# Group statistics alone ahead of the attention stage; x is loaded, normalised and split by row slabs inside it

## The diff under test

The preparation stage keeps the statistics of all four images and drops the normalising, splitting and storing of whole images, the two DRAM tensors and the spare slabs. Three images are loaded at once, in halves, and the raw weights keep memory of their own. Slabs 0 and 1 are normalised and split there, straight from the first image. In the attention stage, each later slab k is loaded from x as 32-bit rows into the one tile `x_rows`, during unit 2k - 5. In unit 2k - 4 ScalarE normalises it after window 1 and copies the high part after window 2, and VectorE subtracts the low part after window 3. GpSimd zeroes a border row for the first and last slab of an image. Steps for units 96 and 97 return at once on every engine. In the diff, "..." marks lines left out; the guards `if n >= UNITS` or `if m >= UNITS` stand in every function of a unit ahead.

```diff
-        y_hi_d = nc.dram_tensor("y_hi_d", (SLABS + 2, P, SLAB), F16, kind="Internal").ap()
...
+        gn = tile(mid, "gn", [P, B, 9], F32)
+        def slab_rows(k):
+            return (1 if k % ROWS == 0 else 0), (WS + 1 if k % ROWS == ROWS - 1 else WS + 2)
+        def inner(part, k):
+            r0, r1 = slab_rows(k)
+            return part[k % 2][:, r0:r1, 1:1 + W]
         def vec(n, p0=0, p1=P):
             return vecs[p0:p1, n:n + 1]
         with ExitStack() as ctx:
-            xb = [tile(ctx, f"xb{i}", [P, HW], F32) for i in range(2)]
...
-                    sp.dma_start(xb[b % 3][:], x[b].rearrange("c h w -> c (h w)")).then_inc(s_x[b % 3], 16)
...
-                load_x(2)
-                for b in range(B):
...
                     for i in range(2):
-                        sp.wait_ge(s_ylo, 2 * b + i + 1)
-                        rows_ = slice(b * ROWS + i * (ROWS // 2), b * ROWS + (i + 1) * (ROWS // 2))
-                        for part, dst in ((y_hi, y_hi_d), (y_lo, y_lo_d)):
-                            sp.dma_start(dst[rows_].rearrange("s c n -> c s n"),
-                                         ap(part[i], YH * WP, 0, P, 0, [[WS * WP, ROWS // 2], [1, SLAB]])
-                                         ).then_inc(s_stored[i], 16)
-                        if i == 1 and b + 3 < B:
-                            load_x(b + 3)
-                for i in range(2):
-                    sp.wait_ge(s_stored[i], 32 * B)
+                        half = slice(i * (HW // 2), (i + 1) * (HW // 2))
+                        sp.dma_start(xb[b % 3][:, half], x[b].rearrange("c h w -> c (h w)")[:, half]).then_inc(s_x[2 * b + i], 16)
+                for b in range(3):
+                    load_x(b)
+                sp.wait_ge(s_ylo, 2)
+                load_x(3)
...
-                    act.wait_ge(s_coef, b + 1)
-                    rows_ = image(b, i * YR, YR if i == 0 else H - YR)
-                    act.activation(rows_, rows_, ACT.Identity, bias=gn[:, b, 8:9], scale=gn[:, b, 7:8]).then_inc(s_nrm, 1)
-                def y_hi_part(b, i):
-                    act.wait_ge(s_nrm, 2 * b + i + 1)
+                def normalise_first():
+                    act.wait_ge(s_coef, 1)
+                    rows_ = xb[0][:, 0:FIRST * W]
+                    act.activation(rows_, rows_, ACT.Identity, bias=gn[:, 0, 8:9], scale=gn[:, 0, 7:8]).then_inc(s_nrm, 1)
+                    act.wait_ge(s_nrm, 1)
                     act.wait_ge(s_zero, BORDERS)
-                    if b:
-                        act.wait_ge(s_stored[i], 32 * b)
-                    act.activation(inner(y_hi, i), image(b, i * (H - YR), YR), ACT.Copy).then_inc(s_yhi, 1)
+                    for k in range(2):
+                        act.activation(inner(slab_hi, k), first_rows(k), ACT.Copy).then_inc(s_yhi, 1)
                 for dst, src in loads:
                     act.dma_start(dst, src).then_inc(s_w, 16)
                 root(0)
...
-                for i in range(2):
-                    norm(0, i)
-                    y_hi_part(0, i)
-                root(1)
-                for i in range(2):
-                    norm(1, i)
-                y_hi_part(1, 0)
-                root(2)
-                for i in range(2):
-                    norm(2, i)
-                y_hi_part(1, 1)
-                y_hi_part(2, 0)
-                root(3)
-                y_hi_part(2, 1)
-                for i in range(2):
-                    norm(3, i)
-                    y_hi_part(3, i)
+                for b in range(1, B):
+                    root(b)
...
@@ -383,18 +346,23 @@
                     ins.then_inc(s_dve, 1)
                     dve.wait_ge(s_dve, steps[0])
-                def coefficients(b):
-                    dve.wait_ge(s_x[b % 3], 16 * (b // 3 + 1))
+                def channel_moments(b):
                     g = [gn[:, b, n:n + 1] for n in range(9)]
                     for n in range(18):
-                        last = dve.bn_stats(stats[:, n, :], xb[b % 3][:, n * 512:(n + 1) * 512])
+                        if n % 9 == 0:
...
@@ -402,12 +370,12 @@
                     after(dve.reciprocal(g[7], g[6]))
                     dve.tensor_scalar(g[8], g[2], -1.0, g[7], ALU.mult, ALU.mult).then_inc(s_coef, 1)
-                def y_lo_part(b, i):
-                    dve.wait_ge(s_yhi, 2 * b + i + 1)
-                    dve.tensor_tensor(inner(y_lo, i), image(b, i * (H - YR), YR), inner(y_hi, i),
-                                      ALU.subtract).then_inc(s_ylo, 1)
+                channel_moments(0)
                 coefficients(0)
+                channel_moments(1)
+                for k in range(2):
+                    dve.wait_ge(s_yhi, k + 1)
+                    dve.tensor_tensor(inner(slab_lo, k), first_rows(k), inner(slab_hi, k), ALU.subtract).then_inc(s_ylo, 1)
                 dve.wait_ge(s_w, LOADED)
...
                 coefficients(1)
-                for half in range(2):
-                    y_lo_part(0, half)
+                channel_moments(3)
                 coefficients(2)
-                for half in range(2):
-                    y_lo_part(1, half)
                 coefficients(3)
-                for b in range(2, B):
-                    for half in range(2):
-                        y_lo_part(b, half)
...
             qblk2 = [[tile(ctx, f"qblk2{s}{g}", [P, FOUR, 2, UN], F16) for g in range(2)] for s in range(2)]
-            slab_hi = [tile(ctx, f"slab_hi{i}", [P, WS + 2, WP], F16) for i in range(2)]
-            slab_lo = [tile(ctx, f"slab_lo{i}", [P, WS + 2, WP], F16) for i in range(2)]
+            x_rows = tile(ctx, "x_rows", [P, WS + 2, W], F32)
             yw_hi = [tile(ctx, f"yw_hi{i}", [P, UW, PIX], F16) for i in range(2)]
...
             def _(sp):
-                def load(row, i):
-                    for part, src in ((slab_hi, y_hi_d), (slab_lo, y_lo_d)):
-                        sp.dma_start(part[i][:].rearrange("p a b -> p (a b)"),
-                                     src[bass.ds(row, 1)].rearrange("s c n -> (s c) n")).then_inc(s_slab[i], 16)
+                def load(k):
+                    if k > 2:
+                        sp.wait_ge(s_slo, k - 2)
+                    (b, j), (r0, r1) = divmod(k, ROWS), slab_rows(k)
+                    sp.dma_start(x_rows[:, r0:r1].rearrange("p a b -> p (a b)"),
+                                 x[b, :, WS * j - 1 + r0:WS * j - 1 + r1].rearrange("c h w -> c (h w)")).then_inc(s_slab, 16)
...
                         copy_hi_queries(u + 2, s + 2)
+                        if s % 2 and (u + 5) // 2 < SLABS:
+                            load((u + 5) // 2)
                         if s % 2 == 0:
                             if s:
                                 store_values(b, j, 0, u)
                             elif before:
                                 store_values(*before, 1, u)
-                            sp.wait_ge(s_proj, 7 * (u + 2))
-                            load(2 * t + i + 2, i)
                             sp.wait_ge(s_loc, u + 2)
...
@@ -671,6 +647,8 @@
                 def project(n, s, g):
+                    if n >= UNITS:
+                        return
...
@@ -786,14 +768,15 @@
                     u, m, n = STEP * t + s, STEP * t + s + 1, STEP * t + s + 2
-                    slab_ready(t, s + 2)
...
                         if w == 3 and past(u):
-                            pe.wait_ge(s_max, 6 * m + 4)
+                            if m < UNITS:
+                                pe.wait_ge(s_max, 6 * m + 4)
+                            else:
+                                pe.wait_ge(s_ote, 2 * u - 1)
                             pe.wait_ge(s_norm, 2 * u)
...
                         if w == 3 and past(u):
-                            pe.wait_ge(s_max, 6 * m + 4)
+                            if m < UNITS:
+                                pe.wait_ge(s_max, 6 * m + 4)
+                            else:
+                                pe.wait_ge(s_ote, 2 * u - 1)
                             pe.wait_ge(s_norm, 2 * u)
...
+                def split_rows(k, w):
+                    (b, _), (r0, r1) = divmod(k, ROWS), slab_rows(k)
+                    rows_ = x_rows[:, r0:r1]
+                    if w == 1:
+                        act.wait_ge(s_slab, 16 * (k - 1))
+                        act.activation(rows_, rows_, ACT.Identity, bias=gn[:, b, 8:9], scale=gn[:, b, 7:8]).then_inc(s_snorm, 1)
+                    if w == 2:
+                        act.wait_ge(s_snorm, k - 1)
+                        act.wait_ge(s_proj, 7 * (2 * k - 2))
+                        act.activation(inner(slab_hi, k), rows_, ACT.Copy).then_inc(s_shi, 1)
...
                 def unit(t, s):
                     u, n = STEP * t + s, STEP * t + s + 2
                     for w in range(UW):
                         hi_parts(n, s + 2, w)
                         weights(u, w)
+                        if s % 2 == 0 and u + 4 < UNITS:
```

(102 more changed lines are left out.)

45 lines of the change are left out of this document (15 added, 30 removed).

## The computation

```python
m = jnp.mean(g, axis=(2, 3, 4), keepdims=True)      # g = x in 32 groups
s = jnp.var(g, axis=(2, 3, 4), keepdims=True)
y = ((g - m) / jnp.sqrt(s + eps)).reshape(v.shape)
local = _bn(_conv(y, w_local2, 0), bn2_s, bn2_b) + _bn(_conv(y, w_local1, 1), bn1_s, bn1_b)
qkv = _conv(y, w_qkv, 0)                            # then cut into 8 x 8 windows
dots = jnp.einsum('wnid,wnjd->wnij', q, k) * scale
attn = jax.nn.softmax(dots + bias[None], axis=-1)
out = jnp.einsum('wnij,wnjd->wnid', attn, v)
out = ax + ay + local                               # ax, ay: mean pools of the attention output
out = _conv(jnp.pad(out, ...), w_dw, (ws - 1) // 2, groups=C)
out = _conv(_bn(out, bnp_s, bnp_b), w_pw, 0)
x = x + out
x = x + _L1_conv_ref(_gn(x), ...)                   # a dynamic 3 x 3 convolution and a static one, fused
```

## Baseline

| What | us |
|---|---|
| median of 3 runs | 2866.7 (2864.6 to 2869.44) |
| profiled execution | 2867.72, span 2865.9 |
| TensorE busy in the span | 2550.4 (89%) |
| VectorE busy | 2097.7 (73%) |
| ScalarE busy | 1585.5 (55%) |
| GpSimd busy | 949.5 (33%) |
| DMA | 129 GB/s in the mean |

### One profiled run, no edit

The page is one execution under the profiler, slowest core; times in us unless marked ns, Lnnn a source line. Parts: engine busy times, 40 slices in busy tenths (PEclk is TensorE's granted clock), DMA queues, the critical chain, the costliest instruction groups (busy, mean ns, idle before and its releaser), DMA issues. The chain is left out here.

```text
span 2865.9 us, 75327 instructions
## 1 busy us (share of the span) xinstructions
PE 2550.4 (89%) x29719; PEld 1471.8 (51%) x29719; DVE 2097.7 (73%) x3714; ACT 1585.5 (55%) x2916; POOL 949.5 (33%) x890
## 2 busy tenths in 40 slices
PE   1029999999999999999999999959999967999999
PEld 1015555555555555555555555524444433555555
DVE  5747777777777777777777777779999946656541
ACT  3525666666666666666666666635555534434331
POOL 2014444444444444444444444422322321000000
PEclk9999999999999999999999999979999987999999
DMA  7743444444444444444444444476767643343411
GB/s 247 280 161 91 117 114 111 110 110 116 117 123 116 110 110 118 115 112 110 110 114 117 120 122 110 110 167 173 184 174 179 169 141 124 101 144 107 122 44 45
DMA packets 288432, 370.38 MB, mean 129 GB/s; under 512 B 177889, under 2 KB 254625, under 8 KB 287073
## 3 DMA queue, kind: packets, MB, share of 16 engines
q1 hardware_dynamic: 283152, 362.25, 48.2%
q10 hardware_dynamic: 4560, 2.48, 0.4%
q0 software_dynamic: 384, 1.00, 0.1%
HBM read 140.88 MB, written 100.59 MB: 84 GB/s over the span
## 5 line engine op out<-in xcount | busy, mean ns | idle before, releaser
L922 POOL TENSOR_TENSOR p_lo<-p,p_hi 128x512 f16<-128x512 f32 x576 | 678.4, 1178 | 901.3 <-ACT p_hi L869 648.7
L868 ACT ACTIVATE p<-ps 128x512 f32<-128x512 f32 x576 | 344.6, 598 | 137.8 <-PE ps L756 135.1
L989 DVE TENSOR_REDUCE mx<-ps 128x8 f32<-128x512 f32 x582 | 392.4, 689 | 15.4 <-PE ps L725 6.4
L869 ACT ACTIVATE p_hi<-ps 128x512 f16<-128x512 f32 x576 | 341.6, 593 | 0.0
L969 DVE TENSOR_TENSOR v_lo<-ps_p,v_hi 64x192 f16<-64x192 f32 x392 | 146.4, 373 | 206.0 <-ACT v_hi L858 200.3
L668 PE MATMUL ps_l<-slab_hi,wl_hi 128*128 128x384 f16 x882 | 294.0, 333 | 0.0
L1480 PE MATMUL ps_c<-z_hi,w_hi 128*128 128x384 f16 (+1 forms) x864 | 283.2, 328 | 11.6 <-DVE z_lo L1672 11.6
L669 PE MATMUL ps_l<-slab_lo,wl_hi 128*128 128x384 f16 x882 | 292.9, 332 | 0.0
L670 PE MATMUL ps_l<-slab_hi,wl_lo 128*128 128x384 f16 x882 | 292.9, 332 | 0.0
L1482 PE MATMUL ps_c<-z_hi,w_lo 128*128 128x384 f16 (+1 forms) x864 | 282.7, 327 | 0.0
L1481 PE MATMUL ps_c<-z_lo,w_hi 128*128 128x384 f16 (+1 forms) x864 | 282.7, 327 | 0.0
(11 more groups left out here) (182 smaller groups left out, 6113.6 us busy)
## 6 DMA issues: line engine op xcount, KB each, us to landing
qblk<-qblk SPq DMA_DIRECT2D x194, 384.0 KB, 5.2
kz_hi<-k_hi SPq DMA_DIRECT2D x194, 96.0 KB, 2.6
xb<-in_x SPq DMA_DIRECT2D x4, 4608.0 KB, 16.3
local_d<-loc SPq DMA_DIRECT2D x48, 384.0 KB, 5.1
attn_d<-o_t SPq DMA_DIRECT2D x48, 384.0 KB, 5.6
o_in<-attn_d SPq DMA_DIRECT2D x128, 144.0 KB, 4.1
l_in<-local_d SPq DMA_DIRECT2D x128, 144.0 KB, 4.0
taps<-in_bands SPq DMA_DIRECT2D x32, 576.0 KB, 5.4
```

Of the source, the lines that this page charges most:

```text
L868: act.activation(p32[w % SLOTS][:], ps_2[w % 2][:], ACT.Exp)
L869: act.activation(p_hi[w % SLOTS][:], ps_2[w % 2][:], ACT.Exp).then_inc(s_exp, 1)
L922: pool.tensor_tensor(p_lo[w % SLOTS][:], p32[w % SLOTS][:], p_hi[w % SLOTS][:], ALU.subtract).then_inc(s_plo, 1)
L989: dve.tensor_reduce(mx[:, w * HALF:(w + 1) * HALF], ps_1[w % 2][:].rearrange("p (h j) -> p h j", h=HALF), AX.X, ALU.max).then_inc(s_max, 1)
```

## Forecast, written ahead of the run

It took VectorE to bound the time ahead of the attention stage, with TensorE nearly full inside it. Terms: 2866.7 - 62 (preparation) + 9 (splits) - 14 (end) = 2799.7 us; predicted 2800 us, range 2780 to 2826 us.

## Measured

New time over old: 0.9766, so faster.

| | before | after |
|---|---|---|
| median | 2867.7 us (4 runs, 2864.6 to 2869.44) | 2801.0 us (4 runs, 2798.1 to 2801.47) |
| ratio | | 0.9766, 95% interval 0.9749 to 0.9783 |
| profiled span | 2865.9 us | 2799.7 us |

A forecast was written before the change was run, and what follows sets the result against it.

The forecast's parts named there:

- The prediction's opening: Ahead of the attention stage, VectorE sets the time: weight work 35.7 to 59.5 us, then splits and stores until 161.3 us.
- The start of the sum: Preparation: image 0 and its coefficients still end near 35 us, since ScalarE first issues the weight loads.
- The rest of the sum for the preparation: VectorE after the coefficients: moments 12.3 us, low parts 2.1, weights 23.8, moments 24.6, aggregations and coefficients about 9; ends near 108.
- the 62 us: Preparation: the saving claimed, as the next stage begins near 110 us instead of 172.
- The splits inside the attention stage: Attention stage: 46 slabs add 125 us of work, nearly all in gaps; 0.2 us a slab reaches TensorE, 9 us back.
- The end of the stage: End of the attention stage: projections, convolution and maxima of two units that do not exist go, saving 14 us.
- The way to a slower kernel: Attention stage: in-order ScalarE delays high parts, TensorE waits for all 125 us added, 2916 us; chance of slower 0.03.

## Afterwards

### Why the prediction was right

It forecast 2800 us, and 2801.0 us was measured. The direction and the mechanism, a preparation without the alternation of splits and stores, were right; that the sum came out so close is luck, since the errors of its terms cancelled: the preparation gave 5.4 us less than forecast and the end of the stage 1.7 us less, while the stage between lost 2.7 us where 9 were counted.

**Main cause.** Of 66.2 us, 56.6 us come from the preparation, whose successor starts at 115.6 us instead of 172.1. Before, whole images were normalised and split by ScalarE and VectorE, stored, and overwritten in the same two tiles. That made two chains of nearly equal length, the work of VectorE and ScalarE and the transfers, which also waited for each other: ScalarE stood 21.3 us for stores before it could overwrite a tile, VectorE 20.2 us for ScalarE. With the splitting cut to one column in 96 and all bytes still stored, the next stage started at 152.7 us; with a sixth of the slabs stored and all the splitting, at 157.7 us; with both reductions, at 114.4 us. Each alone gave 19.4 and 14.5 us, both together 57.7. The change takes away both, so it got 56.6 us. That this is so near 57.7 is chance: the kernel after loses 16.5 us at its start (below), and the one with both reductions still waits for stores, 4.88 us at its end among them. The prediction's opening, that VectorE sets the time there, was half of it: in the kernel before VectorE was busy for 12.5 us of the 20 from 100 to 120 us, and the DMA engines for 0.98 of that time, in the windows view:

```profile
100.00:120.00 20.00, 0.00 (x0) 0.00 (x0) 12.53 (x11) 12.92 (x4) 0.00 (x0) 1.00 0.98 374
```

By that reading a change that took out only the engines' work would have looked as good as this one, and it gave 19.4 us. The Trainium skill says in "DMA: Bandwidth & Descriptors", section "Issuing engines are not separate DMA queues", that transfers from all engines run on the same 16 DMA engines and interleave; by that rule stores and image loads share one rate. The trace agrees: with the splitting cut short in the kernel before, the DMA engines were full from 80 to 100 us at 387 GB/s with an image load and stores together, and at 375 GB/s from 120 to 140 us with stores alone.

**The start of the sum.** The prediction took it that the first coefficients stay at 35 us, because ScalarE issues its weight loads first. The order was right, the time not: they came at 51.5 us. Three images were now issued beside the weights instead of one, and ScalarE's issues of weight loads went slower (the last at 49.3 us instead of 32.9); VectorE waited 27.02 us for the root of one variance, which ScalarE takes only after its last issue. With one of the three images held back until the weights had landed, the last issue fell back to 39.0 us and the kernel to 2789.8 us. This is the step that failed, and it cost 16.5 us.

**The rest of the sum for the preparation** was too long by 9 us: from the coefficients to the end it took 62.9 us where 71.8 were counted. Statistics of one image took 10.8 us, not 12.3, since 18 instructions of 0.68 us start 0.60 us apart; the aggregations and coefficients took 6.2 us and not 9; the weights 22.3 and not 23.8. With 16.5 us of late start, 9 us of shorter work and 2.2 us that the forecast had added in rounding and for the change of stage and that were not needed, the 62 us came out as 56.6.

**The splits inside the attention stage** were priced at 9 us and cost nothing in the steady loop: 93 units took 1594.9 us against 1595.5 before, and cutting the splits to one column of 96 left them at 1594.9. The size of the added work was underrated (the low part took 1.90 us, not 1.03, and the normalisation 1.19 us), and it still fitted: ScalarE had stood idle for 37.4 us per 21 units before the queries' high part alone, and this shrank to 21.7. The stage did lose 3.1 us, in its first unit, where TensorE's granted clock was 0.62 for nine microseconds instead of 1.00. At the low clock this unit took 18.2 us with whole splits, 17.3 with short ones and 17.2 to 17.4 with none; at the full clock 15.4 us with whole splits and 15.0 with none. So 2.2 to 2.8 us go with the clock and 0.4 to 1.0 us with the split. The low clock came also in the kernel before with nothing but the guards added, which change no step ahead of this unit, so it is not the work of the change. What sets the moment at which the clock rises stays open.

**The end of the stage** was priced at 14 us and gave 12.3; with nothing added but the early returns for the two units that do not exist, the kernel before took 2853.3 us, and its last value store came 12.0 us sooner.

**The way to a slower kernel**, that every added microsecond of ScalarE and VectorE reaches TensorE, would have needed a unit without gaps; the same 93 units show that it did not happen.

### What to carry to other kernels

When a stage alternates computing and storing, ask of each chain alone how long it would be: VectorE 76% busy and the DMA engines 80% busy (59.5 to 161.3 us before) were both close to setting the end, and relieving one alone gave a quarter (the stores) or a third (the splits) of what both gave. Work moved into the steady loop is priced from the idle time of the engine just where it is put, not by a toll per step. Loads started early are not free: here they delayed what another engine issued meanwhile, and the first result that waited behind those issues.

### What the runs showed of the hardware

VectorE's low part of a slab took 1.05 and 1.15 us in the preparation, with GpSimd idle, and 1.90 us in the attention stage. The timelines of the kernel after, and of the same kernel with the splits of the stage cut to one column of 96, show why, at the same place of the program:

```profile
729.37 1.15 POOL L938 TENSOR_TENSOR p_lo<-p,p_hi 128x512 f16<-128x512 f32 x1 [1.23 <-ACT p_hi L859]
729.65 1.90 DVE L1050 TENSOR_TENSOR slab_lo<-x_rows,slab_hi 128x960 f16<-128x960 f32 x1
```

```profile
727.71 1.16 POOL L938 TENSOR_TENSOR p_lo<-p,p_hi 128x512 f16<-128x512 f32 x1 [1.23 <-ACT p_hi L859]
727.98 0.95 DVE L1050 TENSOR_TENSOR slab_lo<-x_rows,slab_hi 128x10 f16<-128x10 f32 x1
```

GpSimd's subtraction ends at 730.52 us; VectorE's, begun at 729.65, ends 1.03 us after that, about what its elements take alone. With 10 elements it still lasts 0.95 us and ends 0.06 us after GpSimd's. One of the 46 short ones, in the same run, began 0.10 us before GpSimd's subtraction instead of after it, and took 0.21 us:

```profile
179.43 0.21 DVE L1050 TENSOR_TENSOR slab_lo<-x_rows,slab_hi 128x10 f16<-128x10 f32 x1
```

So where GpSimd's instruction was running, VectorE's waited for its end. The Trainium skill says so in "SBUF — State Buffer", section "SBUF: two separate sides": a VectorE operation with two inputs in SBUF and a GpSimd operation that reads SBUF exclude each other for the whole of an instruction. The trace agrees, with 0.87 us of waiting in 1.90. It cost no time here, as VectorE had room.

The issue of a transfer can hold the issuing engine for long: the same four issues of ScalarE (the identity blocks for the queries) took 9.79 us with three images issued ahead of them, 3.31 us with two, and 2.60 us with one, in the kernel before. SyncE's queue shows it too. In the kernel before with the splitting of the preparation cut to one column, one issue of a store took 8.94 us:

```profile
93.28 8.94 SPq L246 DMA_DIRECT2D y_hi_d<-y_hi  x1
```

The seven other issues of stores of the same tensor took 0.36 to 1.26 us, two of them (0.36 us each, at 128 and 136 us) with the DMA engines just as full. So full DMA engines alone do not hold an issue; what in the queues does was not measured.
